# Tokenizer of a ViT tower on one core: centred convolution weights, tap norms moved behind the key and value product

## The chip, the core and the metric

The kernel runs on one core of a Trainium2 chip. A core has a matmul engine (TensorE, PE), a vector engine (VectorE, DVE), an activation engine (ScalarE, ACT), a general engine (GpSimd, POOL) and a queue that issues transfers (SyncE, SP), each with its own instruction stream; they meet only at semaphores. SBUF is the on-chip memory of 128 partitions, PSUM the memory into which PE writes, here eight banks of 512 columns. The metric is the time of one launch in microseconds on the device. A difference of about 1% can be told from no change.

## What is computed

The program is a tower of a tokenizer and eight stages. The change touches the tokenizer alone (`B` is 64 here):

```python
pe = conv_general_dilated(pixel_values, conv_w, (PS, PS), 'VALID', ...)      # 14 x 14 patches, 588 numbers each
grid = pe.reshape(b, C, h, CS, h, CS)                                       # C = 256, CS = 3: nine taps a window
red = grid.mean(axis=(3, 5)).reshape(b, C, hw).transpose(0, 2, 1)
win = grid.transpose(0, 2, 4, 3, 5, 1).reshape(b, hw, N, C)
q = _ln(red, la_ln_q_g, la_ln_q_b) @ la_wq
kv = _ln(win, la_ln_kv_g, la_ln_kv_b) @ la_wkv
attn = softmax(einsum('bhnd,bhnkd->bhnk', q * scale, k_), axis=-1)
agg = einsum('bhnk,bhnkd->bhnd', attn, v_)
local_out = red + agg @ la_proj_w + la_proj_b
```

`_ln` subtracts the mean over the 256 channels, divides by the root of the variance and applies gain and shift. After it come a global attention over `local_out` with a class token, and `patch_out = local_out @ mod_w + mod_b`. Then a state space layer, experts and further layers work on 320 tokens.

## The kernel before

Every engine has a function `tokenizer()` of its own, and its instructions run in the order in which they are written. Buffers are laid out by hand, and each wait names a semaphore and a count. PE takes PSUM banks in a ring: `take` remembers who reads a bank last, and before it is filled again PE waits for that reader.

The work goes in five chunks of 512 patch columns (the last has 256), 2304 = nine taps x 256 windows in all. For each chunk j, `conv(j)` multiplies 588 x 256 weights with the patches, in two halves m of the channels. Chunk 0 uses plain fp32 (two matmul records each). The others are split into a high part (rounded to fp32r) and a low rest, three matmuls each: ACT makes the high part (`high(j)`), DVE the low part of the weights and of chunk 1, POOL the low parts of chunks 2 to 4. Then DVE copies half 0 from PSUM to `pe_all` (`pe0_copied`) and ACT half 1 (`pe1_copied`).

From `pe_all` DVE adds up the taps into `red` (`gather(j)`, L1474 and L1477). For the tap norm PE makes the mean over the channels (`mean(j)`, L661), DVE subtracts it (`centred(j)`, L1465), ACT squares (`squares`, L2216), PE makes the variance (`variance(j)`, L661), ACT turns it into 1/root (`inverse`, L2225 and L2229), and DVE applies it with gain and shift (`normed(j)`, L1390 and L1489). A `window(k, t)` on PE (L543) multiplies 128 normed tokens of tap k, token tile t (0 or 1), with the 256 x 512 weights of keys and values, four matmul records into one bank. DVE multiplies the key half with the scaled query (`products(t)`, L1533) and sums it per head (L1393). ACT copies the value half (L2260, `v_copied`). After nine taps come the softmax (`shifted`, `weighted`) and the weighted sum, whose transposes for t = 1 PE makes in L719 and L724. The local projection, the global attention and the class token follow.

Of the kernel before, what the change touches and what calls it, by code (L numbers as in the profile page):

```python
# [30 lines left out]
P = 128  # L31
C = 256
# [95 lines left out]
gq_read pe0_copied pe1_copied w_xc w_sq w_logvar w_rstd w_xn red q_copied kq_done v_copied la_shift la_exp agg  # L128
# [32 lines left out]
def tower(nc, small, packed, patches, w_tok, w_mam, w_exp, w_l2, w_l1, w_f1, w_f3, w_l3, w_fh, out):  # L161
    ctx = ExitStack()
    with ctx:
# [80 lines left out]
        xn_all = view(BIG, CT * NP, CT, NP)  # L244
# [14 lines left out]
        def patch_hi(j):  # L259
            n = min(CHUNK, NP - j * CHUNK)  # L260
            if j % 2:
                v = view(BIG_R, 3 * CT * NP, KCT, CHUNK)
                return v[:, 0:KFULL, 0:n], v[0:KREST, KFULL, 0:n]
            return (view(BIG_R, 3 * CT * NP + KCT * CHUNK, KFULL, CHUNK)[:, :, 0:n],
                    view(SCR_R, 1024 + 2 * KCT * C, CHUNK)[0:KREST, 0:n])

# [26 lines left out]
        w_log = view(SCR, 6108, CHUNK)  # L293
        w_rs = view(SCR, 6620, CHUNK)
# [218 lines left out]
        def _(pe):  # L513
# [111 lines left out]
            def tokenizer():  # L625
# [6 lines left out]
                def conv(j):  # L632
                    n = min(CHUNK, NP - j * CHUNK)
                    if j == 0:
                        pe.wait_ge(S["patches_in_0"], 16 * KCT)
                    else:
                        pe.wait_ge(S["w_lo"], j + 1)
                        hi, lo = patch_hi(j), patch_part(PAT_R, j)
# [17 lines left out]
                def stat(kind, j, src, signal):  # L656
                    n = min(CHUNK, NP - j * CHUNK)
                    o = take((kind, j), signal)
                    pe.wait_ge(*emptied((kind, j)))
                    for k in range(CT):  # L660
                        ins = pe.matmul(o[:, 0:n], sm("inv256").to_broadcast([P, P]), src[:, k, j * CHUNK:j * CHUNK + n],  # L661
                                        start=(k == 0), stop=(k == CT - 1))
                    ins.then_inc(*fills((kind, j)))

                def window(k, t):

                    pe.wait_ge(S["w_xn"], k * NW // CHUNK + 1)
# [3 lines left out]
                    ins = product(o[:, :], xn_all[:, :, at:at + P], 0, P, w["la_wkv"], CT)  # L671
                    ins.then_inc(*fills(("kv", k, t)))

                def mean(j):

                    pe.wait_ge(S["pe0_copied"], j + 1)
                    pe.wait_ge(S["pe1_copied"], j + 1)
                    stat("wmean", j, pe_all, "w_xc")

                def variance(j):  # L680

                    pe.wait_ge(S["w_sq"], j + 1)
                    stat("wvar", j, sq_all, "w_logvar")

                for j in range(NCH):
                    conv(j)
                    if j >= 1:
                        mean(j - 1)
                    if 2 <= j < NCH - 1:
                        variance(j - 2)  # L690
                mean(NCH - 1)
                norm_mean("red", red, NW, "red")
                variance(NCH - 3)
                norm_var("red", sq[:, :, 0:NW], NW)
                variance(NCH - 2)
# [6 lines left out]
                ins.then_inc(*fills("gq"))  # L702
                pe.wait_ge(S["ln_out"], 2)
# [5 lines left out]
                variance(NCH - 1)  # L709
                for k in range(TAPS):  # L710
                    window(k, 0)
                for k in range(TAPS):
                    window(k, 1)
                turned = [take(("aggT", m), "aggT_copied", count=CT) for m in range(CT)]
# [14 lines left out]
                o = take("projc", "ln_xc", count=3)  # L729
                pe.wait_ge(*emptied("projc"))  # L730
# [654 lines left out]
        def _(dve):  # L1385
# [11 lines left out]
            def norm(key, x, n, out, gain=None, shift=None):  # L1397

                centred_out(key, x, n)
                scaled(key, xc[:, :, 0:n], n, out, gain, shift)  # L1400

# [41 lines left out]
            def tokenizer():  # L1443
# [3 lines left out]
                norm("cls", z[:, :, 0:2], 2, cls2, "ga_ln_q_g", "ga_ln_q_b")  # L1447
                copy(bias_c, xc[:, :, 1:2]).then_inc(*did())
                dve.wait_ge(S["w_hi"], 1)
                tt(cw_lo, view(WTOK, 0, KCT, C), exact(cw_hi), ALU.subtract).then_inc(*did("w_lo"))  # L1450
# [1439 lines left out]
```

## Time and profile before

| | us |
|---|---|
| median of 3 runs (lowest, highest) | 586.06 (582.34, 588.99) |
| the profiled execution | 585.21 |
| its span, first to last instruction | 583.3 |
| mean granted clock of PE, share of full speed | 0.966 |
| busy: PE, DVE, ACT, POOL | 516.8, 366.5, 258.7, 138.4 |

The profile is one execution, recorded by the hardware. Its page gives busy times, the chain of work that ended last (followed back from the last instruction, at each step to what released it) and the costliest groups; the trace behind it can be asked for a timeline, one line's instructions, or busy times by stretch. L543 is line 543 of the kernel; the line can be that of a helper (`product` is L543, `reduce` is L1393). "SCR<-BIG 128x512" names the buffer written and read. The tokenizer fills the first 118 us of the span.

### The profile page before, as it was taken

The page shows a single profiled execution, that of the slowest core. Times are in us where ns is not written, and L with a number is a line of the kernel's source. Part 1 is how long each engine was busy: PE and PEld are TensorE (multiplying, and loading weights), DVE is VectorE, ACT ScalarE, POOL GpSimd, SP SyncE. Part 2 cuts the span into 40 slices and gives each one's busy share as a digit, 9 for nine tenths or more (in the row PEclk, how much of TensorE's full clock was granted, in tenths as well). Part 3 has the DMA queues.
Part 4 walks back from the last instruction along what each step waited for, and adds up shares of the span by engine and source line. Part 5 has one row for each costly group of instructions (what it writes and reads, how often), then busy time and mean ns, then how long its engine had stood idle before and what let it go on. Part 6 is the DMA issues. An engine that isn't in the chain of part 4 may idle for free.

```text
span 583.3 us, 7573 instructions
## 1 busy us (share of the span) xinstructions
PE 516.8 (89%) x2890; PEld 402.7 (69%) x2890; DVE 366.5 (63%) x654; ACT 258.7 (44%) x459; POOL 138.4 (24%) x93
## 2 busy tenths in 40 slices
PE   4999997898879695799998879999787989999996
PEld 2666543765435353799998868686754876999995
DVE  1376779455886965586684563977355664755553
ACT  2442422137998550265543332443344624644421
POOL 0370000001585693066670005500000040000000
PEclk9999999899998997799999998999988998999999
DMA  9930000025000008900004000000493000000000
GB/s 302 314 136 0 1 2 0 1 81 244 1 0 1 1 0 344 431 9 1 0 2 146 1 0 1 1 2 1 151 436 145 1 0 2 1 1 0 1 1 22
DMA packets 5682, 40.59 MB, mean 70 GB/s; under 512 B 596, under 2 KB 1632, under 8 KB 4368
## 3 DMA queue, kind: packets, MB, share of 16 engines
q1 hardware_dynamic: 5648, 40.13, 17.6%
q8 instruction: 23, 0.38, 0.3%
q14 instruction: 11, 0.09, 0.0%
HBM read 39.80 MB, written 0.33 MB: 69 GB/s over the span
## 4 chain that ended last, share of the span: by engine, by line
PE 68%; DVE 19%; ACT 5%; issue 4%; POOL 3%; DMA 0%; POOLq 0%; DVEq 0%; ACTq 0%
PE bank L543 20%; PE bank L572 8%; PE bank L574 8%; PE bank L573 8%; PE bank L834 5%; DVE SCR L1393 2%; PE bank L600 2%; PE bank L651 2%; PE bank L661 1%; DVE PAT L1685 1%; DVE SCR L1671 1%; PE bank L724 1%; POOL SCR L2677 1%; PE bank L1136 1%; PE bank L1115 1%
## 5 line engine op out<-in xcount | busy, mean ns | idle before, releaser
L2696 POOL TENSOR_TENSOR BIG_R<-BIG,WTOK_R 128x768 fp32r<-128x768 f32 x24 | 46.6, 1957 | 42.5 <-ACT WTOK_R L2279 42.5
L543 PE MATMUL bank<-H,PAT 128*128 128x160 f32 (+1 forms) x256 | 37.5, 303 | 2.5 <-issue 1.2
L572 PE MATMUL bank<-PAT_R,BIG_R 128*128 128x320 f32 x128 | 39.6, 309 | 0.0
L543 PEld LDWEIGHTS bank<-H,PAT 128*128 128x128 f32 (+1 forms) x256 | 34.6, 187 | 5.6 <-issue 3.5
L2179 ACT ACTIVATE SQ<-ZX 128x320 f32<-128x320 f32 x16 | 7.5, 469 | 59.3 <-DVE ZX L1431 59.1
L572 PE MATMUL bank<-WTOK_R,BIG_R 128*128 128x320 f32 x96 | 31.7, 330 | 0.4 <-DVE SCR L1743 0.4
L543 PE MATMUL bank<-WTOK,BIG 128*128 128x512 f32 x72 | 31.1, 592 | 0.0
L1671 DVE TENSOR_TENSOR SCR<-SCR,bank 128x1280 f32<-128x1280 f32 x18 | 26.0, 1483 | 7.8 <-PE bank L817 7.8
L574 PE MATMUL bank<-WTOK_R 128*128 128x320 f32 x96 | 30.8, 321 | 0.0
L573 PE MATMUL bank<-WTOK_R 128*128 128x320 f32 x96 | 30.8, 321 | 0.0
L2331 ACT ACTIVATE SCR<-PAT 128x640 f32<-128x640 f32 x36 | 26.8, 825 | 8.0 <-PE bank L834 8.0
L834 PE MATMUL bank<-SCR,SM 128*128 128x512 f32 (+1 forms) x66 | 26.6, 527 | 2.9 <-POOL SCR L2677 1.7
L1780 DVE TENSOR_TENSOR SCR_R<-SCR,SCR_R 128x320 fp32r<-128x320 f32 x24 | 26.2, 1093 | 0.1
L543 PEld LDWEIGHTS bank<-WTOK,BIG 128*128 128x128 f32 x72 | 13.7, 190 | 16.8 <-issue 16.7
L2279 ACT ACTIVATE WTOK_R<-BIG 128x768 fp32r<-128x768 f32 x24 | 19.6, 837 | 11.7 <-PE bank L574 11.7
L572 PEld LDWEIGHTS bank<-PAT_R,BIG_R 128*128 128x128 f32 x128 | 24.0, 188 | 0.0
L1393 DVE TENSOR_REDUCE SCR<-BIG 128x8 f32<-128x256 f32 (+2 forms) x27 | 23.5, 870 | 0.8
L834 PE MATMUL bank<-BIG,SM 128*128 128x512 f32 (+1 forms) x48 | 21.0, 556 | 2.7 <-POOL BIG L2677 2.7
L2677 POOL TENSOR_TENSOR SCR<-SCR 128x1280 f32<-128x1280 f32 x7 | 20.4, 2926 | 10.8 <-DVE SCR L1671 10.8
L2103 DVE CAST PAT_R<-PAT 128x320 fp32r<-128x320 f32 x24 | 7.8, 327 | 24.0 <-ACT PAT L2626 12.6
L816 PE MATMUL bank<-WTOK_R,BIG_R 128*128 128x320 f32 x32 | 16.8, 525 | 6.2 <-DVE BIG L1671 3.7
L1671 DVE TENSOR_TENSOR BIG<-BIG,bank 128x1280 f32<-128x1280 f32 x14 | 20.2, 1482 | 1.3 <-PE bank L817 1.2
(415 smaller groups left out, 1395.6 us busy)
## 6 DMA issues: line engine op xcount, KB each, us to landing
BIG<-in_w_exp SPq DMA_DIRECT2D x2, 4608.0 KB, 13.4
BIG<-in_w_fh SPq DMA_DIRECT2D x2, 4096.0 KB, 22.6
PAT<-in_patches SPq DMA_DIRECT2D x16, 256.0 KB
PAT<-in_w_l SPq DMA_DIRECT2D x1, 4096.0 KB, 15.2
WTOK<-in_w_tok SPq DMA_DIRECT2D x1, 2304.0 KB, 15.1
PAT<-in_w_l SPq DMA_DIRECT2D x1, 2192.0 KB, 8.7
WMAM<-in_w_mam SPq DMA_DIRECT2D x1, 2048.0 KB, 18.0
WTOK<-in_w_f SPq DMA_DIRECT2D x1, 2048.0 KB, 7.8
```

The costliest lines, as they stand in the source:

```text
L543: ins = pe.matmul(out, w[:, k, m0:m1], x[:, k] if xs is None else xs(k), start=(k == 0), stop=(k == tiles - 1))
L572: pe.matmul(out, wl, x, start=(first and k == 0), stop=False)
L573: pe.matmul(out, wh, y, start=False, stop=False)
L574: ins = pe.matmul(out, wh, x, start=False, stop=(last and k == len(hi) - 1))
L834: ins = pe.matmul(BANK[i][:, 0:n], ident, buf[:, at + c:at + c + n], start=opens(v), stop=closes(v))
L1393: return dve.tensor_reduce(out, a, AX.X, op)
L1671: tt(e, e, over(o, MP), ALU.mult).then_inc(*did("prod"))
L1780: tt(act_lo[e % 2][:, m], mixed[e % 2][:, m], exact(act_hi[e % 2][:, m]), ALU.subtract)\
L2279: act_fn(exp_hi[e % 2][:, at:at + PART], BIG[:, e * N_EXP + at:e * N_EXP + at + PART], ACT.Copy)\
L2331: act_fn(unit[i % NUB][:, c], dl[:, 2 * m:2 * m + 2], ACT.Exp, scale=negA[:, m, n:n + 1])\
L2677: pool.tensor_tensor(a, a, b, ALU.add).then_inc(*did("paired"))
L2696: pool.tensor_tensor(BIG_R[:, c], BIG[:, c], exact(exp_hi[e % 2][:, at:at + PART]), ALU.subtract).then_inc(*did("w_lo"))
```

## The change

**Centred weights.** DVE subtracts from each row of the convolution weights its mean over the 256 output channels, so the output has mean zero over the channels, and `mean`, `centred` and `xn_all` fall away. ACT squares `pe_all` directly, DVE adds the two halves of the squares, and PE makes the variance with the tokens as stationary operand, one column per 128 tokens. `w_rs` now holds one number per token and partition.

**Norm in weights and numbers.** The gain goes into a copy of the key and value weights (`kv_g`). Windows multiply `pe_all` with `kv_g`; 1/root is applied per token when the key product is formed and the value copied. The shift gives a bias for scores (`sc_b`) and for values (`v_bias`), from a product `bkv`.

**Raw mean.** `red` is now the centred mean. The mean that the residual needs comes from the sums of the patches over the taps: POOL adds them (`taps2`) after the low parts, PE multiplies by `conv_mean` (`tapmean`), DVE adds.

**Order.** `high(2)` moves ahead of the copy of conv(0), and squares ahead of the later high parts. PE makes the first four windows before the query. The low parts of the patches go to a buffer of two slots in place of their own place.

The core of the diff, DVE, then ACT and POOL, then PE:

```diff
+                conv_w = view(WTOK, 0, KCT, C)
+                dve.wait_ge(S["conv_w_in"], 16)
+                reduce(conv_mean, conv_w, ALU.add).then_inc(*did())
...
+                for k in range(KCT):
+                    ts(conv_w[:, k], conv_w[:, k], conv_mean[:, k:k + 1], None, ALU.subtract)\
+                        .then_inc(*did("tok_w_set" if k == KCT - 1 else None))
...
+                def squares_summed(j):
...
+                    dve.wait_ge(S["w_sq"], j + 1)
+                    tt(sq_all[:, 0, c], sq_all[:, 0, c], sq_all[:, 1, c], ALU.add).then_inc(*did("w_sum"))
...
                 for j in range(NCH):
                     if j >= 1:
                         gather(j - 1)
+                    if j == NCH - 1:
+                        dve.wait_ge(S["tok_w_in"], 16)
+                        kv = weight(WTOK, W_TOK, "la_wkv")
+                        for m in range(CT):
+                            ts(kv_g[:, m], kv[:, m], sm("la_ln_kv_g", m), None, ALU.mult)\
+                                .then_inc(*did("tok_w_set" if m == CT - 1 else None))
...
                     if j >= 1:
-                        centred(j - 1)
-                    if 2 <= j < NCH - 1:
-                        normed(j - 2)
-                centred_out("red", red, NW)
-                centred(NCH - 1)
-                dve.wait_ge(S["tok_w_in"], 16)
+                        squares_summed(j - 1)
+                squares_summed(NCH - 1)
...
-                        tt(prod_w[:, t, k], o[:, 0:C], q_w[:, t], ALU.mult).then_inc(*did("kq_done"))
+                        stt(prod_w[:, t, k], o[:, 0:C], w_rs[:, 2 * k + t:2 * k + t + 1], q_w[:, t], ALU.mult, ALU.mult)\
+                            .then_inc(*did("kq_done"))
...
+                    act.wait_ge(*did.latest())
+                    squares(j)
+                    if 1 <= j < NCH - 2:
                         high(j + 2)
...
+                pool.wait_ge(S["pe1_copied"], NCH - 1)
+                taps = parts(taps2, CHUNK)
+                add(taps, patch_part(PAT, 0), patch_part(PAT, 1))
+                for j in range(2, NCH - 1):
+                    add(taps, taps, patch_part(PAT, j))
+                first = parts(taps2, NW)
+                add(first, first, parts(taps2[:, :, NW:2 * NW], NW))
+                add(first, first, patch_part(PAT, NCH - 1), "taps_summed")
...
+                    for i in range(min(CHUNK, NP - j * CHUNK) // P):
+                        at = j * CHUNK + i * P
+                        ins = pe.matmul(o[:, i:i + 1], sq_all[:, 0, at:at + P], sm("inv256"), start=True, stop=True)
...
+                window(0, 0)
+                window(1, 0)
+                norm_var("red", sq[:, :, 0:NW], NW)
+                variance(NCH - 1)
+                window(2, 0)
+                window(3, 0)
```

**In POOL's order**, behind its low parts (L2650 and L2651 before, L2681 and L2682 now; 128 partitions and the 76 of the rest): before,

```order
L2650 TENSOR_TENSOR PAT_R<-PAT,BIG_R 128x4x256 [waits w_hi]
L2651 TENSOR_TENSOR PAT_R<-PAT,SCR_R 76x256
L2656 TENSOR_TENSOR BIG_R<-SM 128x16 [waits cls_out]
L2658 MEMSET WTOK_R 128x640 [waits pool_step]
L2661 TENSOR_TENSOR PAT<-PAT 128x640 [waits lags]
```

and now:

```order
L2681 TENSOR_TENSOR BIG_R<-PAT,BIG_R 128x4x256 [waits pe1_copied,w_hi]
L2682 TENSOR_TENSOR SCR_R<-PAT,SCR_R 76x256
L2689 TENSOR_TENSOR BIG<-PAT 128x2048 [waits pe1_copied]
L2689 TENSOR_TENSOR BIG<-PAT 76x512
L2689 TENSOR_TENSOR BIG<-BIG,PAT 128x2048 [waits pool_step]
L2689 TENSOR_TENSOR BIG<-BIG,PAT 76x512
L2689 TENSOR_TENSOR BIG<-BIG,PAT 128x2048 [waits pool_step]
L2689 TENSOR_TENSOR BIG<-BIG,PAT 76x512
L2689 TENSOR_TENSOR BIG<-BIG 128x4x256 [waits pool_step]
L2689 TENSOR_TENSOR BIG<-BIG 76x256
L2689 TENSOR_TENSOR BIG<-BIG,PAT 128x4x256 [waits pool_step]
L2689 TENSOR_TENSOR BIG<-BIG,PAT 76x256
```

Ten additions now stand between the last low part and the next stage, where there was nothing.

**In DVE's order**, from the copy of chunk 3 to the scaling of the query's input: before (L1497 copies a chunk, L1465 is `centred`, L1390 and L1489 `normed`, L1477 `gather`, L1501 the scaling by 1/9),

```order
L1497 COPY BIG<-bank 128x512 [waits bank_full_3]
L1465 TENSOR_TENSOR BIG<-BIG,bank 128x2x512 [waits bank_full_5]
L1390 SCALAR_TENSOR_TENSOR BIG<-BIG,SM,SCR 128x512 [waits w_sq,w_rstd]
L1390 SCALAR_TENSOR_TENSOR BIG<-BIG,SM,SCR 128x512
L1489 TENSOR_SCALAR BIG<-BIG,SM 128x512 [waits dve_step]
L1489 TENSOR_SCALAR BIG<-BIG,SM 128x512
L1477 TENSOR_TENSOR SCR<-SCR,BIG 128x512 [waits w_xn,pe1_copied,pe0_copied]
L1477 TENSOR_TENSOR SCR<-SCR,BIG 128x512 [waits dve_step]
L1497 COPY BIG<-bank 128x256 [waits bank_full_7]
L1477 TENSOR_TENSOR SCR<-SCR,BIG 128x512 [waits pe0_copied,pe1_copied]
L1501 TENSOR_SCALAR SCR<-SCR 128x512 [waits dve_step]
L1465 TENSOR_TENSOR BIG<-BIG,bank 128x2x512 [waits bank_full_1]
```

and now (L1516 copies, L1491 adds the squares, L1503 is `gather`, L1512 `kv_g`, L1520 the scaling by 1/9):

```order
L1516 COPY BIG<-bank 128x512 [waits bank_full_2]
L1491 TENSOR_TENSOR BIG<-BIG 128x512 [waits w_sq]
L1503 TENSOR_TENSOR SCR<-SCR,BIG 128x512 [waits w_sum,pe1_copied,pe0_copied]
L1503 TENSOR_TENSOR SCR<-SCR,BIG 128x512 [waits dve_step]
L1512 TENSOR_SCALAR SCR<-WTOK,SM 128x512 [waits tok_w_in]
L1512 TENSOR_SCALAR SCR<-WTOK,SM 128x512
L1516 COPY BIG<-bank 128x256 [waits bank_full_5]
L1503 TENSOR_TENSOR SCR<-SCR,BIG 128x512 [waits pe0_copied,pe1_copied]
L1520 TENSOR_SCALAR ZX<-SCR 128x2x256 [waits dve_step]
L1491 TENSOR_TENSOR BIG<-BIG 128x512 [waits w_sq]
L1491 TENSOR_TENSOR BIG<-BIG 128x256 [waits w_sq]
```

The work with a PSUM operand (`bank`) and the norm are gone; `kv_g` and the sums of squares stand in their place, all from SBUF to SBUF.

**In PE's order**, behind the last convolution matmul: before (L661 are mean and variance, L555 and L565 those of `red`, 128x512 at L543 a window),

```order
L661 MATMUL bank<-BIG,SM 128x512 [waits w_xc,pe1_copied,pe0_copied]
L661 MATMUL bank<-BIG,SM 128x256 [waits w_logvar,pe1_copied,pe0_copied]
L555 MATMUL bank<-SCR,SM 128x256 [waits pe0_copied,red]
L661 MATMUL bank<-BIG,SM 128x512 [waits pe1_copied,w_sq]
L565 MATMUL bank<-SQ,SM 128x256 [waits w_xc,ln_sq]
L661 MATMUL bank<-BIG,SM 128x512 [waits w_logvar,w_sq]
L543 MATMUL bank<-SCR,WTOK 128x1 [waits pe0_copied,ln_out,tok_w_in]
L543 MATMUL bank<-WTOK,SCR 128x256 [waits pe1_copied,ln_out]
L661 MATMUL bank<-BIG,SM 128x256 [waits w_xc,w_sq]
L543 MATMUL bank<-WTOK,BIG 128x512 [waits w_xc,w_xn]
```

(the first row of each product stands here), and now (L686 is the variance, L557 with 128x1 and 128x256 `gq` and `bkv`, with 128x512 a window, L579 the variance of `red`):

```order
L686 MATMUL bank<-SM,BIG 128x1 [waits pe0_copied,w_sum]
L686 MATMUL bank<-SM,BIG 128x1 x3
L557 MATMUL bank<-SCR,WTOK 128x1 [waits pe1_copied,ln_out,tok_w_in]
L557 MATMUL bank<-SCR,WTOK 128x1 x3
L557 MATMUL bank<-WTOK,SM 128x256 [waits w_logvar]
L557 MATMUL bank<-WTOK,SM 128x256
L557 MATMUL bank<-SM,WTOK 128x1 x4
L557 MATMUL bank<-SCR,BIG 128x512 [waits tok_w_set,pe0_copied,pe1_copied]
L557 MATMUL bank<-SCR,BIG 128x512
L557 MATMUL bank<-SCR,BIG 128x512 [waits pe1_copied]
L557 MATMUL bank<-SCR,BIG 128x512
L579 MATMUL bank<-SQ,SM 128x256 [waits w_logvar,ln_sq]
```

The windows moved ahead of the variance of `red` and the query, and stand behind variance(3).

## Rows read from the trace of the kernel before

**Rows 1.** The page: busy time of each engine, and the chain's shares by engine.

```profile
PE 516.8 (89%) x2890; PEld 402.7 (69%) x2890; DVE 366.5 (63%) x654; ACT 258.7 (44%) x459; POOL 138.4 (24%) x93
...
PE 68%; DVE 19%; ACT 5%; issue 4%; POOL 3%; DMA 0%; POOLq 0%; DVEq 0%; ACTq 0%
```

**Rows 2.** Busy time by stretch: start:end us, length, engines, clock, DMA share, GB/s.

```profile
27.90:48.20 20.30, 19.93 (x75) 13.83 (x74) 14.41 (x12) 8.80 (x11) 11.55 (x6) 1.00 0.30 124
...
68.00:99.10 31.10, 31.10 (x75) 13.66 (x73) 25.73 (x54) 8.69 (x22) 0.00 (x0) 1.00 0.00 1
```

**Rows 3.** Chain that ended last, by time: start us, length us, engine, tile, line.

```profile
47.55 1.73 PE bank L661 x4
...
68.04 15.46 PE bank L543 x36
...
101.63 0.97 DVE BIG L1555
...
102.65 5.93 PE bank L724 x36
```

**Rows 4.** Timeline of DVE, first key product: start, length, engine, line, operation, tiles.

```profile
74.33 0.42 DVE L1533 TENSOR_TENSOR BIG<-bank,SCR 128x256 f32<-128x256 f32 x1
```

**Rows 5.** Timeline of PE between the convolution and the windows.

```profile
59.41 1.88 PE L661 MATMUL bank<-BIG,SM 128*128 128x512 f32 x4
...
63.87 0.95 PE L543 MATMUL bank<-SCR,WTOK 128*128 128x1 f32 x8
65.18 2.00 PE L543 MATMUL bank<-WTOK,SCR 128*128 128x256 f32 x8 [0.36 <-DVE SCR L1420]
```

**Rows 6.** Timeline of all engines, arrival of weights and patches, and ACT's squares.

```profile
6.92 1.25 ACT L2209 ACTIVATE SCR_R<-WTOK 128x1280 fp32r<-128x1280 f32 x1
...
8.21 1.49 DVE L1450 TENSOR_TENSOR SCR_R<-WTOK,SCR_R 128x1280 fp32r<-128x1280 f32 x1 [0.34 <-ACT SCR_R L2209]
...
10.42 10.72 PE L651 MATMUL bank<-PAT,WTOK 128*128 128x512 f32 x20 [3.94 <-issue]
...
15.37 1.91 ACT L2205 ACTIVATE BIG_R<-PAT 128x2048 fp32r<-128x2048 f32 x1 [7.19 <-DMA PAT<-in_patches]
...
31.04 1.06 ACT L2216 ACTIVATE BIG<-BIG 128x1024 f32<-128x1024 f32 x1
```

**Rows 7.** Timeline of POOL from 24 to 45 us.

```profile
28.78 1.27 POOL L2651 TENSOR_TENSOR PAT_R<-PAT,SCR_R 76x512 fp32r<-76x512 f32 x1
31.05 4.61 POOL L2650 TENSOR_TENSOR PAT_R<-PAT,BIG_R 128x2048 fp32r<-128x2048 f32 x1 [1.00 <-ACT BIG_R L2206]
35.62 1.73 POOL L2651 TENSOR_TENSOR PAT_R<-PAT,BIG_R 76x512 fp32r<-76x512 f32 x1
40.04 2.40 POOL L2650 TENSOR_TENSOR PAT_R<-PAT,BIG_R 128x1024 fp32r<-128x1024 f32 x1 [2.69 <-ACT SCR_R L2206]
```

**Rows 8.** DVE near POOL: two timeline rows, then three lines' instructions (ns min/median/max).

```profile
24.64 0.69 DVE L1497 COPY BIG<-bank 128x512 f32<-128x512 f32 x1 [1.61 <-PE bank L649]
...
31.14 5.08 DVE L1477 TENSOR_TENSOR SCR<-SCR,BIG 128x512 f32<-128x512 f32 x1
...
L1477 DVE TENSOR_TENSOR SCR<-SCR,BIG x8: 691/693/5076, 22.3 to 57.2; 128x512 f32<-128x512 f32 x8
...
L1780 DVE TENSOR_TENSOR SCR_R<-SCR,SCR_R x24: 483/1225/2282, 248.6 to 306.7; 128x320 fp32r<-128x320 f32 x24
...
L1671 DVE TENSOR_TENSOR SCR<-SCR,bank x18: 1478/1480/1489, 150.9 to 207.1; 128x1280 f32<-128x1280 f32 x18
```

**Rows 9.** DVE by form, 20 to 110 us: count, busy us, mean ns, idle.

```profile
L1393 DVE TENSOR_REDUCE SCR<-WTOK 128x2 f32<-128x512 f32 x1 | 0.7, 678 | 0.0
...
L1501 DVE TENSOR_SCALAR SCR<-SCR 128x512 f32<-128x512 f32 x1 | 0.4, 426 | 0.0
```

**Rows 10.** Busy time of PE with granted clock, around the transposes.

```profile
103.00:106.40 3.40, 3.40 (x19) 3.40 (x18) 1.33 (x2) 0.00 (x0) 0.00 (x0) 0.50 0.00 0
106.40:109.00 2.60, 2.16 (x19) 1.97 (x18) 0.42 (x1) 0.38 (x1) 0.00 (x0) 1.00 0.00 0
```

More of the change, by code:

```diff
@@ L654, in conv @@
                         ins.then_inc(*fills(("conv", j, m)))
[L656 to L663, printed above, removed]
                 def window(k, t):
-                    pe.wait_ge(S["w_xn"], k * NW // CHUNK + 1)
                     o = take(("kv", k, t), "v_copied")
@@ L687, in tokenizer @@
                     if j >= 1:
-                        mean(j - 1)
-                    if 2 <= j < NCH - 1:
[L690 to L695, printed above, removed]
+                        variance(j - 1)
                 pe.wait_ge(S["tok_w_in"], 16)
@@ L708, in tokenizer @@
                 ins.then_inc(*fills("q"))
-                variance(NCH - 1)
-                for k in range(TAPS):
+                for k in range(4, TAPS):
                     window(k, 0)
@@ L1517, in tokenizer @@
                 scaled("red", xc[:, :, 0:NW], NW, redn, "la_ln_q_g", "la_ln_q_b")
-                for j in range(NCH - 3, NCH):
-                    normed(j)
                 dve.wait_ge(*filled("gq"))
@@ L1524, in tokenizer @@
                         .then_inc(*did("gq_read" if m == CT - 1 else None))
-                for m in range(CT):
-                    ts(xc[:, m, 0:NW], xc[:, m, 0:NW], bias_c[:, m], None, ALU.add).then_inc(*did())
                 dve.wait_ge(S["q_copied"], 1)
+                dve.wait_ge(*filled("bkv"))
+                o = result("bkv")
+                tt(kb_q, q_w, over(o[:, 0:C], 2), ALU.mult).then_inc(*did())
+                copy(v_bias, o[:, C:C + CT]).then_inc(*did("tok_w_set"))
+                dve.wait_ge(*did.latest())
+                reduce(sc_b.rearrange("p t h -> p (t h)"), kb_q.rearrange("p t (h d) -> p (t h) d", d=DH), ALU.add)\
+                    .then_inc(*did())
                 def products(t):
@@ L1538, in shifted @@
                 def shifted(t):
+                    dve.wait_ge(*did.latest())
+                    tt(sc[:, t], sc[:, t], over(sc_b[:, t], TAPS), ALU.add).then_inc(*did())
                     dve.wait_ge(*did.latest())
@@ L1568, in tokenizer @@
                 weighted(1)
+                dve.wait_ge(*filled("tapmean"))
+                taps = result("tapmean")[:, 0:NW]
+                stt(red, over(taps, CT), 1.0 / TAPS, xc[:, :, 0:NW], ALU.mult, ALU.add).then_inc(*did())
+                dve.wait_ge(*did.latest())
+                for m in range(CT):
+                    ts(xc[:, m, 0:NW], xc[:, m, 0:NW], bias_c[:, m], None, ALU.add).then_inc(*did())
+                dve.wait_ge(*did.latest())
                 dve.wait_ge(*filled(("aggT", 0)))
-                copy(aggT[:, 0], result(("aggT", 0))[:, 0:NW]).then_inc(*did("aggT_copied"))
+                ts(aggT[:, 0], result(("aggT", 0))[:, 0:NW], v_bias[:, 0:1], None, ALU.add).then_inc(*did("aggT_copied"))
                 dve.wait_ge(*filled("projc"))
```

134 lines of the change are left out of this document (77 added, 57 removed).

## Prediction

> **What bounds the kernel now.** I read the page's busy shares and chain first. TensorE (PE) is busy for 89% of the span and carries 68% of the chain that ended last, VectorE (DVE) 19% [rows 1]. But the tokenizer, the only part that changes, is the first 118 us of 583.3, so I split it with busy times by stretch [rows 2]. PE is full during the convolution (19.93 of 20.30 us) and during the key and value windows (31.10 of 31.10). GpSimd (POOL) has nothing to do after 43 us [rows 7]. The chain in order of time [rows 3] shows what a change must move: conv(3) ends at 47.55, windows run from 68.04, then DVE's weighted sum and the key products of the second token tile end last, the third softmax step starts at 101.63, and PE's transposes start at 102.65. Everything after follows that start, with no transfer on the way before the experts. So the question is: when does `prod_w[:, 0, 0]`, DVE's first key product (74.33, [rows 4]), start? Between it and 101.63 lie 27.3 us.
>
> **What the change removes.** On PE: five mean products and the wide variance products. Each 512-wide one costs 1.72 us (x4 row, 1.88 with its drain) [rows 5]. The new variance is four 128-column weights against one column; eight matmul records of that kind take 0.95 us [rows 5], so per chunk 3.44 becomes 0.95. On DVE: `centred` and `normed`, five times each. And the windows no longer wait for the normed chunks, only for the copied convolution and `kv_g`. If nothing else stood in the way, conv(4) would end near 48.5, variance(3) near 52.5 us (squares, their sum and the copies behind it), `gq` and `bkv` add 0.95 + 0.87 + 0.95 (0.87 for four 256-wide records, from 2.00 for eight), and window(0,0) would start near 56 instead of 68. That is the gain on offer.
>
> **What it adds at the start.** DVE centres the weights before conv(0): reduce over 1280 columns about 1.49 us (the subtraction of that size, [rows 6]), a small scaling, and five of 256 columns at about 0.3 (an estimate from 0.43 for 512, [rows 9]), about 3.2 in all. conv(0) starts at 10.42 on its patches, and `conv_w` was there by 6.92, when ACT read it [rows 6]. Even from 6.92 the centred weights are ready by 10.1, so this is hidden; its cover is the patch transfer, and without cover it would cost the full 3.2.
>
> **What it adds on POOL, and what that does to DVE.** POOL gets five sums of patches: three of 2048 + 512 columns (4.60 + 1.27 us) and two of 1024 + 256 (2.40 and about 0.7, a little over half of 1.27): 23.9 us [rows 7]. They begin when conv(3) is copied. POOL was idle there, and the result is wanted only after the windows, so they look free. They are not, for this reason [rows 7, 8]: L1477, an addition of two SBUF operands, takes 0.69 us alone. Started at 31.14 it took 5.08 us: POOL's 4.61 us instruction ran to 35.66, and 0.56 later DVE was done. In turn POOL's next instruction took 1.73 instead of 1.27. The same in the experts: L1780 takes 483 ns alone, median 1225, up to 2282. So a held DVE instruction waits until POOL's instruction in progress ends, takes one turn, and POOL's next goes after it. Instructions with a PSUM operand are not held: L1671 lies between 1478 and 1489 ns in all 18, many of them beside POOL's sums of the next stage, and the copy at 24.64 took its 0.69 beside a 4.59 us POOL instruction.
>
> The conv stage pays this first. high(2) moves ahead of the copy of conv(0), but waits for its patches: PE started on the first at 10.42, ACT on the second at 15.37 [rows 6], so by the same step about 20.3. POOL then runs from 22.7 to 28.6. gather(0), DVE's copy and addition, is held by both POOL instructions, and the copy of conv(1) half 0 behind it slips from 24.64 to about 29.2. Behind that wait ACT's squares(1) and high(3) (1.06 + 1.91, and about 0.6 for its short part), POOL's low part of chunk 3 (about 6.3), and conv(3). Sum: 29.9 + 3.5 + 6.3 = 39.7; conv(3) takes 7.1 and its copy 0.6, so 47.4, where before its end at 47.55 and the copy gave 48.2 [rows 3]. PE's 5 us of saved means are nearly all lost: the low part is late next.
>
> At 47.4 POOL's 23.9 us begin, and DVE has this queue: gather(3) (2 additions), `kv_g` (2 scalings), the copy of conv(4), gather(4), the scaling by 1/9, the sum of squares 3. PE's variance(3) waits for the last of them, and behind variance(3) in PE's order stand `gq`, `bkv` and every window. The four two-operand ones are held by the rows above. The three scalings have one SBUF operand and no row shows such an instruction beside POOL. Bounds: not held (as the reduce or a PSUM copy) or held like an addition. I take held: L1501 moves 512 columns in 426 ns, a reduce of 512 takes 678 and the PSUM copy 0.69 [rows 8, 9]; at that rate they fetch two elements where the others fetch one, as an addition does.
>
> The Trainium skill says so outright: "GPSIMD Engine Reference", "Key points", has the SBUF interfaces shared with VectorE and contention with instructions of two SBUF inputs or in a 2-port mode, and "VectorE: DVE Perf Modes" puts fp32 tensor_scalar between SBUF tiles in that mode. The rows above agree for two inputs; by the rule the sum is the one with seven held instructions, by the rows on two inputs alone the one with four.
>
> **The sum.** Seven held instructions let seven POOL instructions pass: 4.60+1.27+4.60+1.27+4.60+1.27+2.40 = 20.0, plus their own turns, 4 x 0.56 + 3 x 0.3 = 3.1 (0.3 is 0.43 less the 0.13 that L1477 saved): variance(3) at 70.5. Where DVE gets the first turn, or both scalings of `kv_g` go in one turn, it is about 2.3 less; I take 69.5. Then 0.95 + 0.95 + 1.82 = 3.7, and windows start at 73.2. PE has stood idle for 18 us by then. After the idle ahead of 102.65 (the last window ended near 99) the granted clock was 0.50 for 3.4 us [rows 10]; nineteen L724 records filled those 3.40 us where they later take 2.16, a cost of 1.2, and conv(0)'s twenty records, at the very start, took 10.72 against 8.6 at the windows' 0.43 each, a cost of 2.1 [rows 3, 6]. I take 1.7: windows at 74.9. Next the query: windows 0 and 1 (3.44), the variance of `red` and variance(4) (1.4), windows 2 and 3 (3.44), q (1.9), its copy (0.6), `kb_q`, the bias copy and the reduce (1.6): 12.4, first key product at 87.3, against 74.33: +13.0. From there the stretch is as long as before: the scaled product takes a little longer than 0.42 [rows 4], PE waits 0.9 for the first bank at window 5, then is the bound again at 1.72 a window through tile 0, and DVE through the weighted sum and tile 1, 27.3 as before. `tapmean` (ten 256-wide records, 2.2 us) falls into PE's wait ahead of 102.65; the later `red` and bias work falls into DVE's wait for the transposes. Made against the profiled execution (585.21 us, span 583.3, 1.9 around it): 585.2 + 13.0 = 598.2. The median shown is 586.06, 0.15% above, well inside the spread of its runs (582.34 to 588.99), so I leave it at **598**.
>
> **Rivals.**
> (A) *The scalings are not held.* Four turns: 4.60+1.27+4.60+1.27 + 2.2 = 14.0, from 46.4 (gather(0)'s copy is free too): variance(3) at 60.4, windows with the clock at 65.8. But POOL now runs on until about 73, and the query's two-operand scalings are held once more (1.5), so the first product is at 79.7, +5.4: 590.6.
> (B) *Faster: DVE wins each turn.* If POOL's pause between two sums lets DVE's queue through, the holds fall away. First product at 68.6, 5.7 us earlier: 579.5. It decides if DVE's seven instructions cost under 8 us more than alone. Against it: after L1477's first hold the second was held again, and L1780's median.
> (C) *Holds are longer*: POOL passes two instructions per turn, or gather(1), (2) and the squares lose more in the conv stage, or the half clock costs double. 6 us more: 604. No row shows two.
> (D) *Nothing changes*: PE is the bound, and the windows were never early. Needs DVE lateness of exactly the 12 us gained; it is the overlap of A and B, about 585.
>
> **How the numbers follow.** Forecast 0.62, A 0.20, B 0.07, C 0.06, D 0.05. The forecast's own range is 594 to 602 (one turn more or less, 2.3; clock 1.2 to 2.1, or twice). To reach 8 in 10 the range takes in most of A: 588.5 to 603. A measurement of this kernel tells about 1% from no change, 5.9 us. Faster: B. Within 1%, to 591.9: D and three quarters of A, a little of the forecast, 0.21. Slower: the rest, 0.71; faster 0.08.
>
> **What would show it.** Right: L1503 (gather) and L1512 (`kv_g`) rows of several us between 47 and 71, each ending shortly after a POOL L2689 instruction; PE idle from about 51 to 70 with variance(3) released by DVE; then a half-clock stretch; window(0,0) at 73 to 75. If `kv_g`'s rows stay near 0.5 while the additions are long, A is right. If L1503 stays near 0.7 beside L2689, the whole reading is wrong, and the time falls below 582. If conv(3) ends later than 49, the conv stage was undercounted.

## The result, and the profile after

| | before | after |
|---|---|---|
| median (range), us | 587.52 (582.34 to 590.22, 4 runs) | 604.46 (600.92 to 607.12, 4 runs) |
| profiled execution; its span, us | 585.21; 583.3 | 605.38; 603.6 |

The ratio is 1.0301, 95% interval 1.0246 to 1.0356: slower, by more than the 598.0 forecast and past the end of the range (603.0). All ratios below compare fast executions only, while a median takes in all of them, which matters for x6 and x8, where one execution of four took 2777.23 and 686.18 us.

The page of the kernel after, where it answers to [rows 1]: busy times by engine, the chain's shares, and two of its groups.

```profile
PE 516.4 (86%) x2900; PEld 406.7 (67%) x2904; DVE 379.7 (63%) x648; ACT 257.0 (43%) x459; POOL 164.2 (27%) x103
...
PE 64%; DVE 21%; ACT 6%; issue 4%; DMA 2%; POOL 2%; SPq 1%; POOLq 0%; DVEq 0%; ACTq 0%
...
L1414 DVE TENSOR_REDUCE SCR<-BIG 128x8 f32<-128x256 f32 (+2 forms) x27 | 23.5, 870 | 0.8
L686 PE MATMUL bank<-SM,BIG 128*128 128x1 f32 x36 | 5.9, 282 | 20.5 <-DVE BIG L1491 20.5
```

The one line that matters is the last: PE's new narrow variance is busy for 5.9 us, and PE stood idle ahead of it for 20.5, released by DVE's sum of squares (L1491). PE's busy total hardly fell, though PE has less to multiply: the mean granted clock was 0.85 and 0.76 in two of the stretches where it worked. Busy time by stretch (start:end, length, PE, PEld, DVE, ACT, POOL, granted clock, DMA share, GB/s), against [rows 2]:

```profile
31.00:54.00 23.00, 22.99 (x112) 19.60 (x111) 9.19 (x9) 7.63 (x13) 13.11 (x5) 0.85 0.13 54
54.00:72.20 18.20, 0.01 (x1) 0.01 (x1) 18.00 (x9) 2.00 (x5) 17.96 (x8) 0.61 0.00 0
72.20:92.70 20.50, 19.02 (x61) 13.09 (x62) 7.24 (x14) 2.31 (x7) 3.61 (x3) 0.76 0.00 1
92.70:121.30 28.60, 26.15 (x68) 12.41 (x66) 25.51 (x53) 9.06 (x20) 0.00 (x0) 1.00 0.00 1
```

For 18 us PE has nothing to do while DVE and POOL are both "busy" all the time. That is what a held engine looks like: a wait that the profile counts as work. DVE and POOL in that stretch (timeline: start, length, engine, line, operation, tiles, count):

```profile
50.23 6.81 DVE L1503 TENSOR_TENSOR SCR<-SCR,BIG 128x512 f32<-128x512 f32 x2 [2.48 <-ACT BIG L2262]
56.97 6.11 DVE L1512 TENSOR_SCALAR SCR<-WTOK,SM 128x512 f32<-128x512 f32 x2
63.01 0.41 DVE L1516 COPY BIG<-bank 128x256 f32<-128x256 f32 x1
63.55 4.44 DVE L1503 TENSOR_TENSOR SCR<-SCR,BIG 128x512 f32<-128x512 f32 x1
68.02 1.37 DVE L1520 TENSOR_SCALAR ZX<-SCR 128x512 f32<-128x512 f32 x1
69.31 3.69 DVE L1491 TENSOR_TENSOR BIG<-BIG 128x512 f32<-128x512 f32 x2
...
73.63 1.60 DVE L1527 TENSOR_SCALAR SCR<-SCR 128x2 f32<-128x2 f32 x1
```

```profile
50.22 6.27 POOL L2689 TENSOR_TENSOR BIG<-PAT 128x2048 f32<-128x2048 f32 x2 [1.88 <-ACT BIG L2262]
56.58 12.53 POOL L2689 TENSOR_TENSOR BIG<-BIG,PAT 128x2048 f32<-128x2048 f32 x4
69.19 3.53 POOL L2689 TENSOR_TENSOR BIG<-BIG 128x1024 f32<-128x1024 f32 x2
```

Seven DVE instructions, two of L1503, two of L1512 (`kv_g`), L1503, L1520 and the first of L1491, took 50.23 to 72.1. One by one they end 0.28 to 0.55 us after a POOL instruction does, which is their own turn. The copy from a bank (L1516) took its 0.41 in the middle of it. The chain that ended last, in order of time, for the whole tokenizer (against [rows 3]):

```profile
23.14 4.47 DVE SCR L1500
27.63 1.65 DVE SCR L1503
...
30.53 1.58 PE bank L686 x8
...
50.23 5.16 DVE SCR L1503
...
57.05 6.04 DVE SCR L1512 x2
...
72.19 1.87 PE bank L686 x8
74.06 10.15 PE bank L557 x28
...
92.17 8.86 PE bank L557 x20
...
121.32 3.73 PE bank L744 x31
```

The transposes (L744) start at 121.32 instead of 102.65: 18.7 of the 20.3 us by which the span grew. The other 1.6 lie behind them.

### The profile page after: what moved, and what is told of

The parts are those of the page before. It is cut to its first block, busy times and chain, and to the rows that moved or that the text cites. A ratio compares the mean times of both kernels' runs of the same rounds, so it can differ in the third digit from the quotient of the medians.

```text
span 603.6 us, 7596 instructions
## 1 busy us (share of the span) xinstructions
PE 516.4 (86%) x2900; PEld 406.7 (67%) x2904; DVE 379.7 (63%) x648; ACT 257.0 (43%) x459; POOL 164.2 (27%) x103
## 4 chain that ended last, share of the span: by engine, by line
PE 64%; DVE 21%; ACT 6%; issue 4%; DMA 2%; POOL 2%; SPq 1%; POOLq 0%; DVEq 0%; ACTq 0%
PE bank L557 20%; PE bank L586 8%; PE bank L587 8%; PE bank L588 8%; PE bank L855 5%; DVE SCR L1503 2%; DMA PAT<-in_patches 2%; PE bank L614 2%; SPq L2801 1%; DVE PAT L1714 1%; ACT SCR L2360 1%; DVE SCR L1512 1%; DVE SCR L1700 1%; PE bank L662 1%; POOL SCR L2725 1%
## 5 line engine op out<-in xcount | busy, mean ns | idle before, releaser
L557 PE MATMUL bank<-H,PAT 128*128 128x160 f32 (+1 forms) x256 | 37.5, 302 | 2.5 <-issue 1.2
L557 PEld LDWEIGHTS bank<-H,PAT 128*128 128x128 f32 (+1 forms) x256 | 34.6, 187 | 5.5 <-issue 3.4
L557 PE MATMUL bank<-SCR,BIG 128*128 128x512 f32 x72 | 33.2, 619 | 1.5 <-DVE SCR L1542 1.5
L586 PE MATMUL bank<-WTOK_R,BIG_R 128*128 128x320 f32 x96 | 31.6, 330 | 0.4 <-DVE SCR L1772 0.4
L557 PEld LDWEIGHTS bank<-SCR,BIG 128*128 128x128 f32 x72 | 14.1, 200 | 18.5 <-issue 15.2
L1414 DVE TENSOR_REDUCE SCR<-BIG 128x8 f32<-128x256 f32 (+2 forms) x27 | 23.5, 870 | 0.8
L686 PE MATMUL bank<-SM,BIG 128*128 128x1 f32 x36 | 5.9, 282 | 20.5 <-DVE BIG L1491 20.5
L2776 POOL TENSOR_TENSOR SCR<-SCR,PAT 128x256 f32<-128x256 f32 (+3 forms) x12 | 7.1, 629 | 54.8 <-DVE PAT L2103 54.8
```

Source lines behind the costliest of these rows:

```text
L557: ins = pe.matmul(out, w[:, k, m0:m1], x[:, k] if xs is None else xs(k), start=(k == 0), stop=(k == tiles - 1))
L586: pe.matmul(out, wl, x, start=(first and k == 0), stop=False)
L1414: return dve.tensor_reduce(out, a, AX.X, op)
```

## The experiments

All are timed against the kernel before: ten executions each of x2, x7, x10 and x11, four of the others. "First key product" is DVE's `prod_w[:, 0, 0]`: 74.33 before [rows 4], 92.75 after. The kernel before was run beside each: its medians lay between 587.0 and 589.9.

### Does POOL's work make the loss?

**x2_sums_cut** leaves out all of the patch sums but the last small one, so the raw mean that it computes is not the reference's.

```diff
-                add(taps, patch_part(PAT, 0), patch_part(PAT, 1))
-                for j in range(2, NCH - 1):
-                    add(taps, taps, patch_part(PAT, j))
                 first = parts(taps2, NW)
-                add(first, first, parts(taps2[:, :, NW:2 * NW], NW))
-                add(first, first, patch_part(PAT, NCH - 1), "taps_summed")
+                add(first, patch_part(PAT, NCH - 1), patch_part(PAT, NCH - 1), "taps_summed")
```

> The changed kernel with POOL's five sums of patches cut to one (the last patch chunk added to itself), so POOL adds 3.1 us instead of 23.9 behind conv(3); the raw mean in the residual is therefore wrong, all other work is the same. Theory H (DVE's instructions between SBUF tiles are held by POOL's sums, and PE waits behind them at a halved clock): the first key product moves from 92.75 us to about 75, variance(3) starts near 58 instead of 72.2, time 587 to 591 where the changed kernel has 604.5. Rival O (the new order of PE and DVE, variance(3) ahead of the windows and the longer DVE queue, is slow by itself): 602 to 605, the first key product stays near 90.

Measured: 587.58 us, ratio 1.0013 (0.997 to 1.0057). First key product at 76.9, variance(3) at 56.14. The same DVE lines, beside nothing from 52.5 us on:

```profile
49.62 3.45 DVE L1503 TENSOR_TENSOR SCR<-SCR,BIG 128x512 f32<-128x512 f32 x2 [2.48 <-ACT BIG L2262]
52.99 0.87 DVE L1512 TENSOR_SCALAR SCR<-WTOK,SM 128x512 f32<-128x512 f32 x2
```

`kv_g` takes 0.87 for two where it took 6.11. The loss is the sums'. The run shows a second thing: without them the change is worth nothing either.

**x4_before_sums** is the kernel before with the same ten POOL additions put in at the same place (conv(3) copied), in place over patches that nobody reads again. (Two waits on POOL far later, one in DVE's and one in ACT's order, are left out here; they hold nobody.)

```diff
+                pool.wait_ge(S["pe1_copied"], NCH - 1)
+                taps, first = cols(0, 0, CHUNK), cols(0, 0, NW)
+                for j in range(1, NCH - 1):
+                    add(taps, taps, cols(j, 0, CHUNK))
+                add(first, first, cols(0, NW, 2 * NW))
+                add(first, first, cols(NCH - 1, 0, NW))
```

> The kernel before, with POOL's five sums of the same sizes added behind conv(3) (over patches that are no longer read; nobody uses the sums; two waits on POOL far later hold nobody). Theory H: ten POOL instructions let ten DVE instructions between SBUF tiles pass one by one, so the scaling of the query's input moves from 63.6 us to about 77 and the transposes from 102.65 to 117 or more with the clock: 602 to 606, nearly the whole loss of the change and more. Rival O: POOL's sums are free, 586 to 589.

Measured: 606.06 us, ratio 1.0337 (1.0236 to 1.0437), first key product at 93.26. The sums alone cost the old kernel as much as the whole change. Its normalized chunks are held, and its additions (two of each; alone they take 1.42, 0.88 and 1.42):

```profile
53.94 6.64 DVE L1390 SCALAR_TENSOR_TENSOR BIG<-BIG,SM,SCR 128x512 f32<-128x512 f32 x2 [2.37 <-ACT SCR L2230]
60.62 6.00 DVE L1489 TENSOR_SCALAR BIG<-BIG,SM 128x512 f32<-128x512 f32 x2
66.76 4.28 DVE L1477 TENSOR_TENSOR SCR<-SCR,BIG 128x512 f32<-128x512 f32 x2
```

### What does one held instruction cost?

**x8_kvg_early** moves `kv_g`'s two scalings from behind conv(3) into conv(3), where POOL pauses.

```diff
-                    if j == NCH - 1:
+                    if j == NCH - 2:
                         dve.wait_ge(S["tok_w_in"], 16)
```

> The changed kernel with the two scalings of kv_g during conv(3), in a gap of POOL, instead of behind it; nothing else. It prices the disputed term, scalings with one SBUF operand. Theory (they are held like additions, 4.71 and 1.48 us in the trace against 0.48 alone): two POOL instructions fewer pass before variance(3), which comes at 67 to 68 instead of 72.2, the first key product at 88 to 89 instead of 92.75, time 599 to 601. Rival (the long rows only stand for a queue that would wait as long without them): variance(3) within 1 us of 72.2 and 604.

Measured: 600.17 us, ratio 1.0252 (1.0206 to 1.0298); variance(3) at 67.32 instead of 72.19, first key product at 89.26. The two rows:

```profile
42.82 0.88 DVE L1512 TENSOR_SCALAR SCR<-WTOK,SM 128x512 f32<-128x512 f32 x2
...
62.28 6.39 DVE L1491 TENSOR_TENSOR BIG<-BIG 128x512 f32<-128x512 f32 x2
```

Scalings with one SBUF operand are held like additions, and two fewer in the queue make variance(3) 4.9 us earlier, of which 1.0 comes from an earlier start of the sums (49.2 against 50.2). The gain is not the full 6.11, since the sum of squares (L1491) now meets the longer POOL instructions: 6.39 for two, where it had 3.69.

**x5_sums_split** keeps the sums and cuts each wide one into four of a quarter of the columns.

```diff
-                    for i in range(2):
-                        pool.tensor_tensor(out[i], a[i], b[i], ALU.add).then_inc(*did(signal if i else None))
+                    for k in range(KFULL):
+                        pool.tensor_tensor(out[0][:, k], a[0][:, k], b[0][:, k], ALU.add).then_inc(*did())
+                    pool.tensor_tensor(out[1], a[1], b[1], ALU.add).then_inc(*did(signal))
```

> The changed kernel, each of POOL's 2048-column additions split into four of 512 columns (and each 1024 into four of 256): POOL's work is the same, its instructions are short. Theory H with one POOL instruction per held DVE instruction: seven holds of at most about 1.3 us each, variance(3) at about 62 instead of 72.2, time 590 to 595. If DVE and POOL only share bandwidth, or POOL is served first as long as it has work: 603 to 606 as before the split.

Measured: 593.51 us, ratio 1.0139 (1.0003 to 1.0275), variance(3) at 59.95, first key product at 82.34. POOL works no less, only in shorter instructions:

```profile
52.27 2.89 DVE L1512 TENSOR_SCALAR SCR<-WTOK,SM 128x512 f32<-128x512 f32 x2
```

2.89 for the two, against 6.11. So a held instruction pays for the length of POOL's instructions and not for POOL's total work (busy 167.4 us here, 164.2 in the kernel after). The Trainium skill says the same in "SBUF — State Buffer", "SBUF: two separate sides": the pair of ports that the two engines share is an exclusive lock, taken for a whole instruction, and the other engine blocks. The rows here agree: 2.89 with short POOL instructions, 6.11 with long ones.

### What does the half clock cost?

**x3_pe_filled** puts filler matmuls on PE where it would stand idle: five of 256 columns behind conv(1), 20 of 512 behind conv(4). **x9_pe_filled_longer** is the same with 22; it is shown here. The helper `filler(n, x, signal)`, left out, issues n matmuls of `x` into the next bank of the ring.

```diff
                 for j in range(NCH):
                     conv(j)
+                    if j == 1:
+                        filler(5, w["conv"][:, 0, :], (S["conv_w_in"], 16))
+                    if j == NCH - 1:
+                        filler(22, weight(WMAM, W_MAM, "W_in")[:, 0, 0:512], (S["mam_w_in"], 16))
```

> The changed kernel with idle PE time filled by matmuls that nobody reads: 5 of 256 columns behind conv(1), 20 of 512 columns behind conv(4). Theory H with its clock part: the granted clock stays 1.00 from 14 us to 100 us; conv(2) no longer takes 11 us but 7.1 (saves about 2.8 to 3.4), and the stretch from variance(3) on runs at full speed (saves about 4.9); DVE's held instructions stay as long as they are. Time about 596.5 (595 to 599). If the half clock was no part of the loss: 604 to 605. If the fillers only push back what waits behind them: 605 or more.

Measured: 603.37 us, ratio 1.0289 (1.0177 to 1.04): no gain that can be told. variance(3) came at 69.8, 2.4 us earlier, but the filler had run out at 68.74 and the clock fell to 0.50 all the same, at 71.1 and for 10.2 us. The expectation of 596.5 failed, since it had the clock stay up. That left the clock's price open, hence the second:

> The changed kernel with filler matmuls on PE, as before five of 256 columns behind conv(1), but 22 of 512 columns behind conv(4) instead of 20, so that PE stays busy until variance(3) is released. The sums, the holds and the order are those of the changed kernel; only the clock should differ. Theory (the part of the loss that the prediction undercounted is the half clock that follows PE's idle): conv(4) ends near 51.6, the filler at 70.5, and from there variance(3), gq, bkv take 3.8 us, windows start at 74.3 instead of 79.05, transposes at 116.6, time 596 to 598. Rival (the narrow matmuls themselves bring the clock down, or the half clock costs little): half clock again and 600 to 604.

Measured: 599.53 us, ratio 1.0216 (1.0146 to 1.0286), 1.5 past the 596 to 598 expected. Now the clock holds, behind the same narrow matmuls as in x3, so it is not they alone that bring it down. The stretch from variance(3) to the first key product, by its two parts, first in the kernel after and then here:

```profile
72.20:79.00 6.80, 6.80 (x28) 6.44 (x29) 4.04 (x5) 0.47 (x2) 3.61 (x3) 0.50 0.01 2
79.00:92.70 13.70, 12.22 (x34) 6.65 (x35) 3.20 (x9) 1.84 (x5) 0.00 (x0) 0.89 0.00 0
```

```profile
70.30:73.80 3.50, 3.50 (x30) 3.37 (x28) 3.43 (x5) 0.47 (x2) 3.17 (x3) 1.00 0.00 0
73.80:86.00 12.20, 10.72 (x36) 6.00 (x36) 3.43 (x11) 1.84 (x5) 0.00 (x0) 1.00 0.00 0
```

20.5 us with the clock at half for the first 9.9 of them, 15.7 with the full clock throughout: the half clock costs 4.8 behind this gap. The figure is read from two traces; the intervals of the two ratios, x9's and the changed kernel's, overlap. Transposes start at 114.56, 6.8 earlier than in the kernel after; 2.0 of that is given back behind them (the span is 4.8 shorter), in the stages that none of these edits touches, whose mean granted clock is 0.95 here and 0.96 in the kernel after.

### Can the sums be put elsewhere?

**x1_sums_late** makes POOL wait until the query's layer norm is out.

```diff
-                pool.wait_ge(S["pe1_copied"], NCH - 1)
+                pool.wait_ge(S["ln_out"], 2)
+                pool.wait_ge(S["pe1_copied"], NCH)
```

> The changed kernel with one edit: POOL's five patch sums wait until the query's layer norm is out (about 72 us) instead of starting when conv(3) is copied. The same POOL instructions, at another place. Theory (POOL's sums cost time only by the DVE instructions with SBUF operands that they hold, and only where PE waits for those): gathers, kv_g and the squares sum go unheld, variance(3) is at 56 as with the sums cut, the first key product at 77 to 78; the sums then lie beside the key products, which read PSUM and stay at 0.48 us each, and hold only the three additions around the softmax and the weighted sum of the first tile; transposes at 105.5 to 109, time 588 to 592. Rival (the sums cost their own time wherever they stand, or hold the key products too): key products of well over 0.48 us each and 598 to 604.

Measured: 598.63 us, ratio 1.0245 (1.0187 to 1.0303), outside the 588 to 592 of the theory. variance(3) did come at 55.30 and the key products stayed at 0.47, but the first of them was at 80.58, not 77, because the sums began one instruction too early:

```profile
70.93 4.75 DVE L1536 TENSOR_SCALAR SCR<-SM,bank 128x128 f32<-128x128 f32 x2
79.19 0.69 DVE L1541 TENSOR_TENSOR SCR<-SCR,bank 128x512 f32<-128x512 f32 x1 [3.51 <-ACT SCR L2276]
```

L1536 scales the head queries and frees the bank that PE's query product needs. Its tensor lies in SBUF, and only its number per partition is read from the bank. Two of 128 columns took 4.75 us (0.48 in x2); PE waited 3.5 for the bank, its clock fell again (76.9, for 6.8 us), and the first product slipped by 3.7. Later the softmax step of tile 0 was held as well. That is not all of the miss: transposes start at 113.23, 10.6 later than before, while the span (601.2) is 17.9 longer; the other 7.3 lie in the stages behind, which the edit doesn't touch.

**x6_windows_first** leaves the sums and changes the order: `kv_g` during conv(3), each convolution copy ahead of the gather before it, L1536 ahead of the query's norm, and windows (0,0) and (1,0) ahead of variance(3).

```diff
-                    if j >= 1:
+                    if 1 <= j < NCH - 1:
                         variance(j - 1)
...
                 window(1, 0)
+                variance(NCH - 2)
                 norm_var("red", sq[:, :, 0:NW], NW)
                 variance(NCH - 1)
                 window(2, 0)
-                window(3, 0)
```

> The changed kernel in another order, sums where they were: kv_g is scaled during conv(3) instead of behind it, each convolution copy goes ahead of the gather before it, the head queries are scaled ahead of the query's layer norm, and PE takes windows (0,0) and (1,0) ahead of variance(3). Theory: windows no longer wait for held instructions and start at about 56, but the query still does: two gathers, the third, the scaling by 1/9 and the following ones are held by POOL's 24 us, so the query comes at 74 to 77, the first key product at 79 to 82, time 590 to 596, with a PE idle of about 10 us and a half clock behind it. Rival (PE's order was the fault and the holds don't matter once windows are early): first key product at 68 to 70 and 578 to 582.

Measured: 598.87 us, ratio 1.0222 (1.0158 to 1.0285). Windows start at 58.64, 20 us earlier than in the kernel after, and win 9 at the first key product (83.79); PE then waits 8.25 us for the same sum of squares:

```profile
58.64 3.68 PE L557 MATMUL bank<-SCR,BIG 128*128 128x512 f32 x8
70.57 1.87 PE L686 MATMUL bank<-SM,BIG 128*128 128x1 f32 x8 [8.25 <-DVE BIG L1491]
```

The place of the wait was as expected; the first product came 1.8 us after the end of the 79 to 82 given, and the time lies past the 590 to 596: three of the four executions took 596.38, 596.77 and 600.98. That early windows alone bring it to 580 is excluded.

**x7_windows_first_sums_late** has both edits.

> Both edits together: windows first as above, and POOL's sums only after the query's layer norm. Theory: conv(4) ends near 52, windows at 55, PE never stands idle long enough for its clock to fall before the windows are done, query copy near 66, first key product at 67 to 69; from there PE is the bound with 15 windows at 1.72 us, transposes at 95 to 99 against 102.65 before: 578 to 583, faster than both kernels. If the sums beside the first softmax steps hold the weighted sum (2.6 us alone) by 5 us or more and PE runs out of free banks: 584 to 588.

Measured: 589.12 us, ratio 1.0027 (0.9984 to 1.007), above both the 578 to 583 of the theory and the 584 to 588 of its worse case. The first key product is at 68.68, 5.7 us earlier than before, as expected. But the transposes start at 102.37, where 95 to 99 was expected and 102.65 stood before: the gain is given back in tile 0's softmax, where DVE is now the bound and the sums hold it.

```profile
79.68 1.21 DVE L1560 TENSOR_TENSOR SCR<-SCR 128x72 f32<-128x72 f32 x1
...
81.24 0.87 DVE L1564 TENSOR_TENSOR SCR<-SCR 128x72 f32<-128x72 f32 x1
...
83.00 1.54 DVE L1572 TENSOR_TENSOR SCR<-SCR 128x72 f32<-128x72 f32 x1
84.58 2.97 DVE L1577 TENSOR_TENSOR BIG<-BIG,SCR 128x2304 f32<-128x2304 f32 x1
```

The three small ones take 0.23 each without POOL, the last 2.56: 3.3 us of holds, most of it not where the worse case had it (the weighted sum, L1577). Besides, only three windows were ahead of the query, so PE paced the last products of tile 0: the nine took 11.0 us, against 9.2 in x8: another 1.8, which was missing from the expectation.

**x10_combined** starts from x7, adds the first two chunks while POOL waits at 40 us, puts the key bias behind the first five key products, and a fourth window ahead of the query; **x11_combined_split** splits the sums besides, as above.

```diff
+                    if j == 3:
+                        add(taps, taps, patch_part(PAT, 1))
```

> The kernel with windows first and late sums, and three more edits: POOL adds the first two patch chunks while it waits for the convolution at 40 us (in place, into the dead first chunk), so that 18 us of sums are left instead of 24; the key bias (bkv, kb_q and their reduce) comes behind the first windows and the first five key products; a fourth window goes ahead of the query. Theory: first key product at 67 to 68, products of tile 0 end at 78 to 79, sums end at 83, PE is the bound to about 94, transposes at 97 to 99 against 102.65 before and 102.4 with late sums alone: 581 to 584. If conv(4) is late by the addition at 40 us (POOL's low part of chunk 4 ends after 50): 585 to 587.

> The combined kernel with each wide patch sum of POOL split into four of a quarter of the columns. Theory: POOL is busy for longer (each small one costs more per column) but a held DVE instruction waits 1.3 us at most instead of 4.5; since only the softmax operations and the weighted sum of tile 0 are beside the sums, the gain over the combined kernel is 0 to 2 us. Rival: the sums now last past 88 us and hold the weighted sum several times: 1 to 3 us slower than the combined kernel.

Measured: 590.8 us, ratio 1.008 (1.0044 to 1.0116), and 586.2 us, ratio 1.0003 (0.9959 to 1.0048). The pause at 40 us was no free place:

```profile
35.26 8.88 DVE L1504 TENSOR_TENSOR SCR<-SCR,BIG 128x512 f32<-128x512 f32 x2
44.06 1.75 DVE L1492 TENSOR_TENSOR BIG<-BIG 128x512 f32<-128x512 f32 x1
```

DVE's gather was held through it, variance(2) stood behind it, and PE idled 8.01 us ahead of conv(3); first key product at 74.04 instead of 67 to 68. With the sums split it is at 70.81. Both missed what was expected of them: x10 is 4 us above its worse case, by this hold and not by POOL's low part (it ended at 48.88), and x11 gains 4.6 over x10 instead of 0 to 2, since splitting also shortens this hold (PE idled 2.67 us there). Neither beats the kernel before by an amount that can be measured; x7 and x11 equal it, and beat the changed kernel by 2.7 and 3.0%, by the ratios.

## Why the prediction was wrong

**The direction and the mechanism were right.** The two-operand additions and the one-operand scalings were held, one POOL instruction per turn (for the scalings the sum followed their rates in the rows; L1512's rows and x8 bear it out). Seven held instructions were priced at 22.1 us (47.4 to 69.5); the trace has 21.9 (50.23 to 72.1), and x4, x5 and x8 change it as that mechanism says. So close a fit is partly luck: the sum was 23.1, less 1.0 for a first turn that DVE might get. It got none (POOL began at 50.22, DVE at 50.23), and the whole came to 1.9 over the 20.0 of POOL's seven instructions, where the sum had 3.1. The Trainium skill, "VectorE: DVE Perf Modes", "Mode 2×_2P — use both read ports for one tensor", has an fp32 scaling between SBUF tiles use both read ports, and "GPSIMD Engine Reference", "Key points", names contention with such instructions; L1512's 6.11 us for two, against 0.87 in x2, agree. Rival A (scalings not held) falls by L1512's rows and x8; B and D by the profile after. Of C, which gave 604, "the half clock costs double" is what came, and more than double; its other causes, two POOL instructions per turn and longer holds in the conv stage, did not.

**The step that failed is the term "I take 1.7" for the half clock behind the gap.** It was priced from a stretch of 3.4 us [rows 10] and from conv(0). The second is no price of the half clock: in the kernel before the granted clock was 1.00 there.

```profile
10.00:14.20 4.20, 3.78 (x5) 1.00 1.06 346
14.20:20.00 5.80, 5.80 (x14) 1.00 0.84 274
```

(Length, PE, clock, DMA share, GB/s; why conv(0)'s first records are slow stays open.) Behind an idle of 18 us the clock stayed at half for 9.9 us of resumed work (72.2 to 82.1), through variance(3), `gq`, `bkv` and most of the first window, and cost 4.8 by x9: 3.1 more than taken. Rows at the two clocks price such a stretch per microsecond (half of it is lost); its length was taken from one short case. What sets the length stays open here: behind gaps of 18.2, 2.8 (x2) and 1.07 us (x3) it was 9.9 to 10.2 us, behind 3.5 us in the kernel before it was 3.4.

**The second miss is the conv stage, 2.8 us.** gather(0)'s hold slipped the copy of conv(1) to 29.20, as forecast (29.2). But PE stood idle for 2.33 us ahead of variance(0) at 30.53, the clock fell, and conv(2) ran at half from 30.9:

```profile
30.90:37.70 6.80, 6.80 (x21) 5.54 (x21) 1.10 (x2) 2.45 (x3) 4.27 (x1) 0.50 0.46 190
37.70:44.00 6.30, 6.30 (x33) 5.33 (x32) 2.80 (x4) 2.18 (x3) 1.53 (x2) 1.00 0.00 1
```

21 matmuls in 6.8 us, and then 33 in 6.3. conv(3)'s copy ended at 50.15 instead of 47.4. The prediction had named the sign, conv(3) ending later than 49; it ended at 49.51. The prediction's working had this late start and gave it no clock term at all.

**The balance**, by the profiled executions: the first key product came at 92.75, 5.5 after the 87.3 of the forecast (the two terms make 5.9, the others are 0.4 shorter); from there to the transposes it took 28.6 where before had 28.3, as forecast; 1.6 more lie behind them. That is the 7.2 between 598.2 and 605.38.

**A premise that didn't decide the forecast was wrong too: the gain on offer.** "If nothing else stood in the way" windows would start at 56. x2 takes the sums out of the way, and they start at 62.82 with the first key product at 76.9, later than before's 74.33: variance(3) still waits for DVE's queue (PE idle 2.76 us at 53.4), and the clock is at half for 10.2 us from 56.3. So the saved PE work (about 10 us by the prediction's prices, 2.49 for each of four full chunks) bought nothing: PE waited for DVE, and worked slower. Only the new order got windows earlier and at full clock, at 58.64 in x6 and 56.61 in x7.

## What to carry to other kernels

Before giving an "idle" GpSimd elementwise work between SBUF operands, list VectorE's instructions beside it that have two SBUF operands, and the copies and scalings from SBUF to SBUF (a reduction was not held here): each may wait for a whole GpSimd instruction, however small it is itself, and what cures it is short GpSimd instructions (x5 won back about half of the loss) or a place where nobody waits for such work. Where a change opens a gap on TensorE, price it as idle plus lost clock, at every gap. A matmul saved ahead of a wait saves nothing: look first at what the wait is for.

## What the runs showed that was not expected

- Narrow instructions are held too: a scaling of two columns (L1527) took 1.60 us beside POOL (shown above), and alone, in x2:

```profile
57.05 0.17 DVE L1527 TENSOR_SCALAR SCR<-SCR 128x2 f32<-128x2 f32 x1
```

- A one-operand copy between SBUF tiles is held as well: L1500 took 4.47 us in the chain shown, beside a POOL instruction of 4.62 (the row below). The reduction (L1414, 0.67 at 72.9, inside a POOL addition), bank copies (0.41) and products of a bank's tensor (0.47 in x1) were not held.

```profile
22.70 4.62 POOL L2681 TENSOR_TENSOR BIG_R<-PAT,BIG_R 128x2048 fp32r<-128x2048 f32 x1 [22.25 <-ACT SCR_R L2235]
```

- The stages behind the tokenizer, which no edit touched, took between 479 and 488 us of the span (479.3 in x5, 480.6 before, 482.3 after, 488.0 in x1), counted from the first transpose, at mean granted clocks of 0.97 (x5), 0.96, 0.96 and 0.94 (x1). So 2 us gained in one stage may not be seen in the total.
